# Weight loads of a recommendation tower cut into pieces and moved in time

### Which function is being tuned?

```python
e = jnp.stack([tbl_0[ids[:, 0]], ..., tbl_31[ids[:, 31]]], axis=1)   # [2048, 32, 256]
dots = jnp.einsum('bnd,bmd->bnm', e, e)
z = dots[:, iu, ju]                       # upper triangle, 496 columns
h = jnp.concatenate([z, dense_ctx], axis=1)
h = jnp.maximum(h @ W_top1 + b_top1, 0.0) # 512 x 512
h = jnp.maximum(h @ W_top2 + b_top2, 0.0) # 512 x 256
y = h @ W_top3                            # 256 x 1
```

### What does the change do?

`w1_last_sb` moves from `parts` to a new tensor `room`, which also holds `stage` and `rest`; to make place, the row numbers are added in place in `ids`. The plain W1 goes in eight pieces of 256 KB, one per tile after the packing of tiles 2 to 9. W1 goes in five pieces and W2 in four, each issued once TensorE has transposed one more pair, 14 to 22. The `want` load for tile 2 goes ahead of them.

```diff
-        rows = sb("rows", [P, NG], I32)
-        stage = sb("stage", [P, 2, VT // 2 * D])
-        rest = sb("rest", [P, VT // 2 * D])
+        room = sb("room", [P, NJP * H1])
-        flat_parts = parts[:, :, :, :, :].rearrange("p i f v d -> p (i f v d)").bitcast(F32)
-        w1_last_sb = flat_parts[:, 0:NJP * H1].rearrange("p (j n) -> p j n", j=NJP)
+        stage = room[:, 0:VT * D].rearrange("p (i n) -> p i n", i=2)
+        rest = room[:, VT * D:VT * D + VT // 2 * D]
+        w1_last_sb = room[:, :].rearrange("p (j n) -> p j n", j=NJP)
...
+W1_AT = [14, 16, 18, 20, 22]
+W2_AT = [15, 17, 19, 21]
+W1_LAST_FROM = 2
...
-            sp.dma_start(w1_sb[:, :, :], w1).then_inc(consts_loaded, 16)
-            sp.dma_start(w2_sb[:, :, :], w2.rearrange("(k p) n -> p k n", p=P)).then_inc(consts_loaded, 16)
+            sp.dma_start(want[:, 0, :, :], picked_ids[2:3, :].broadcast_to([P, K * P])).then_inc(want_loaded[0], 16)
+            for q in range(min(W1_AT + W2_AT), max(W1_AT + W2_AT) + 1):
+                sp.wait_ge(transposed, q)
+                if q in W1_AT:
+                    j = W1_AT.index(q)
+                    sp.dma_start(w1_sb[:, j, :], w1[:, j, :]).then_inc(consts_loaded, 16)
+                if q in W2_AT:
+                    k = W2_AT.index(q)
+                    sp.dma_start(w2_sb[:, k, :], w2[k * P:(k + 1) * P, :]).then_inc(consts_loaded, 16)
...
-            sp.wait_ge(picked_out, len(pick_order))
-            sp.dma_start(w1_last_sb, w1_last).then_inc(last_loaded, 16)
+                if t == W1_LAST_FROM:
+                    sp.wait_ge(high_kept, 2 * K)
+                    sp.wait_ge(middle_kept, 2 * K)
+                    sp.wait_ge(low_kept, 2 * K)
+                if W1_LAST_FROM <= t < W1_LAST_FROM + NJP:
+                    j = t - W1_LAST_FROM
+                    sp.dma_start(w1_last_sb[:, j, :], w1_last[:, j, :]).then_inc(last_loaded, 16)
...
-                    in_offset=bass.IndirectOffsetOnAxis(ap=rows[:, g:g + 1], axis=0),
+                    in_offset=bass.IndirectOffsetOnAxis(ap=ids[:, g:g + 1], axis=0),
```

More of the change, by code:

```diff
@@ L46 @@
 NQ = -(-NG // PAIR)
+CONSTS = NJ + 4 + 3
 RING = 20
@@ L323, in _ @@
             for t in range(NT - 2):
-                if t + 2 < NT:
-                    if t > 0:
-                        sp.wait_ge(hot_made, picks_until(t))
+                if 0 < t < NT - 2:
+                    sp.wait_ge(hot_made, picks_until(t))
                     sp.dma_start(want[:, t % 2, :, :],
@@ L425, in layer1 @@
                     if t == 0:
-                        pe.wait_ge(consts_loaded, 80)
+                        pe.wait_ge(consts_loaded, 16 * CONSTS)
                     else:
@@ L437, in plain_layer1 @@
                     pe.wait_ge(dots_high, unit_number(t, len(units_of(t))))
-                    pe.wait_ge(last_loaded, 32)
+                    pe.wait_ge(last_loaded, 16 * (NJP + 1))
                     if t < LAST:
@@ L562, in _ @@
             dve.wait_ge(first_ids_loaded, 16)
-            nc.vector.tensor_tensor(rows[:, 0:STARTS[1]], ids[:, 0:STARTS[1]], base[:, 0:STARTS[1]], ALU.add).then_inc(rows_ready, 1)
+            nc.vector.tensor_tensor(ids[:, 0:STARTS[1]], ids[:, 0:STARTS[1]], base[:, 0:STARTS[1]], ALU.add).then_inc(rows_ready, 1)
             nc.vector.memset(wide[0:Q, :, 0, :], 0.0).then_inc(wide_zeroed, 1)
             dve.wait_ge(ids_loaded, 32)
-            nc.vector.tensor_tensor(rows[:, STARTS[1]:], ids[:, STARTS[1]:], base[:, STARTS[1]:],
+            nc.vector.tensor_tensor(ids[:, STARTS[1]:], ids[:, STARTS[1]:], base[:, STARTS[1]:],
                                     ALU.add).then_inc(rows_ready, 1)
@@ L626, in relu1 @@
                 if t == 0:
-                    act.wait_ge(consts_loaded, 80)
+                    act.wait_ge(consts_loaded, 16 * CONSTS)
                 for b in range(KH):
```

### What does the profiler show before the change?

How to read it: one execution, slowest core, us unless ns; L and a number is a source line. 1 busy time by engine, 2 the same in 40 slices (tenths; PEclk the granted TensorE clock), 3 DMA queues, 4 the chain that set the end, 5 groups by cost and what they waited for, 6 DMA issues and landing times.

```text
span 587.0 us, 30022 instructions
## 1 busy us (share of the span) xinstructions
PE 541.9 (92%) x13536; PEld 502.8 (86%) x13536; DVE 310.2 (53%) x1064; ACT 273.5 (47%) x636; POOL 421.3 (72%) x447
## 2 busy tenths in 40 slices
PE   1768799999999899999999999999999989999797
PEld 1667699999989799998998989999989979998697
DVE  2987645536465544646365364655366364652431
ACT  2675436254454524545363445546253453625352
POOL 6777777777777777777777777777777777777700
PEclk9798899999999999999999999999999999999899
DMA  6786433434443343433434343443434344337300
GB/s 185 241 282 202 121 107 111 124 106 123 112 117 111 110 122 106 125 110 110 119 111 123 105 126 109 117 114 110 122 106 126 108 111 119 109 109 251 110 13 1
DMA packets 27619, 72.56 MB, mean 124 GB/s; under 512 B 8622, under 2 KB 11610, under 8 KB 27236
## 3 DMA queue, kind: packets, MB, share of 16 engines
q0 software_dynamic: 21120, 57.70, 34.2%
q1 hardware_dynamic: 6084, 12.71, 7.1%
q10 hardware_dynamic: 288, 0.23, 0.1%
HBM read 69.89 MB, written 0.01 MB: 119 GB/s over the span
## 4 chain that ended last, share of the span: by engine, by line
PE 82%; POOL 9%; issue 6%; DMA 2%; ACT 1%; DVE 0%
PE pick_ps L415 31%; PE gram_ps L398 16%; PE tr_ps L377 15%; PE mlp_ps L430 10%; POOL emb L363 9%; PE mlp_ps L454 4%; PE mlp_ps L446 2%; PE mlp_ps L461 1%; DMA emb<-tables,rows 1%; PE tr_ps L446 1%; ACT xt L272 0%; ACT h L629 0%; DMA base<-table_base 0%; DVE wide L297 0%; ACT wide L297 0%
## 5 line engine op out<-in xcount | busy, mean ns | idle before, releaser
L363 POOL DMA_INDIRECT emb<-tables,rows x440 | 420.5, 956 | 135.5 <-issue 128.6
L415 PE MATMUL pick_ps<-hot,parts 128*128 128x128 bf16 x3456 | 210.9, 222 | 3.8 <-DVE hot L535 3.7
L415 PEld LDWEIGHTS pick_ps<-hot,parts 128*128 128x128 bf16 x3456 | 199.1, 99 | 7.3 <-issue 4.2
L272 DVE COPY xt<-tr_ps 128x512 f32<-128x512 f32 (+1 forms) x128 | 81.7, 653 | 163.2 <-PE tr_ps L377 162.6
L377 PE MATMUL tr_ps<-ident,emb 128*128 128x128 f32 x880 | 129.7, 280 | 30.9 <-issue 17.2
L535 DVE TENSOR_SCALAR hot<-want,row_of 128x128 bf16<-128x128 uint16 x576 | 101.6, 273 | 84.1 <-PE pick_ps L415 83.6
L377 PEld LDWEIGHTS tr_ps<-ident,emb 128*128 128x128 f32 x880 | 98.2, 143 | 36.3 <-issue 32.6
L616 ACT COPY xt<-pick_ps 128x256 f32<-128x256 f32 x72 | 44.3, 615 | 174.1 <-PE pick_ps L415 173.5
L398 PEld LDWEIGHTS gram_ps<-xt 128*32 128x32 f32 x8192 | 94.3, 110 | 34.6 <-issue 29.7
L398 PE MATMUL gram_ps<-xt 128*32 128x32 f32 x8192 | 114.5, 200 | 7.1 <-issue 4.0
L272 ACT COPY xt<-tr_ps 128x512 f32<-128x512 f32 (+1 forms) x128 | 79.6, 642 | 82.6 <-PE tr_ps L377 81.1
(11 more groups left out here) (35 smaller groups left out, 127.2 us busy)
## 6 DMA issues: line engine op xcount, KB each, us to landing
emb<-tables,rows POOLq DMA_INDIRECT x440
stage<-picked SPq DMA_DIRECT2D x10, 512.0 KB, 3.9
want<-picked_ids SPq DMA_DIRECT2D x15, 160.0 KB
parts<-w_last SPq DMA_DIRECT2D x1, 2048.0 KB, 8.6
w_sb<-w SPq DMA_DIRECT2D x1, 1280.0 KB
w_sb<-w SPq DMA_DIRECT2D x1, 512.0 KB
dots<-low SPq DMA_DIRECT2D x14, 30.0 KB
out<-y SPq DMA_DIRECT2D x16, 0.5 KB
```

The lines of the kernel that those rows point to most:

```text
L272: return copy(here.rearrange("p h s (a f) -> p a h s f", f=nf), src)
L363: nc.gpsimd.indirect_dma_start(out=emb[:, g % RING, :], out_offset=None, in_=tables, in_offset=bass.IndirectOffsetOnAxis(ap=rows[:, g:g + ...
L415: last = nc.tensor.matmul(pick_ps[:, h, :], parts[:, i, f, v, h * P:(h + 1) * P], hot[:, n % 2, v, :], start=(v == 0 and i == 0), stop=(v ...
```

### How long did it take before?

| what | value |
|---|---|
| time, median of 3 (lowest to highest) | 588.36 us (586.17 to 588.77) |
| profiled execution: its own time, and its span | 588.79 us, 587.0 us |
| TensorE busy (PE) | 541.9 us, 92% |
| GpSimd busy (POOL) | 421.3 us, 72% |
| VectorE, ScalarE busy | 310.2 us, 273.5 us |
| ten loads of tables, 512 KB each, issued | from 2.15 us to 38.80 us |
| W1 (1280 KB) and W2 (512 KB) issued | at 38.85 and 39.33 us |
| plain W1 (2048 KB) issued; issue to landing | at 532.81 us; 8.6 us |
| first and last gather on GpSimd | 3.23 and 556.62 us |
| one gather on GpSimd, and the idle time before it | 0.95 us and 0.30 us as a rule |
| last pair transposed, first L377 matmul | 568.51 us |

### What was predicted before the run?

From about 65 us TensorE's chain of waits bounds the kernel, GpSimd's gather issue beside it without slack. 1.0 us sure plus 4.3 us at somewhat over one half gives about 3.4 us: 588.36 to 585.0 us, 8 in 10 within 582.0 to 588.8.

### Did it help?

New time over old: 0.9972, so close to no change.

The change takes 586.21 us (median of 20 runs, 584.68 to 588.62) against 587.92 us before (20 runs): a ratio of 0.9972, 95% interval 0.9962 to 0.9982. That is 1.7 us less; the interval spans 1.1 to 2.2 us. The profiled execution has a span of 585.6 us (before 587.0 us).

The account below looks back on a forecast made before the run.

Parts of the forecast that it names:

- the second stand: At 552.57 us TensorE stands 1.92 us inside a group of products; taken for instructions fetched late behind the load, as likely as not.
- The clock: After the 552.57 us stall the clock falls to 0.83 over 13 us, costing about 2.4 us; probably stays up without the stall.
- The start: Between 40 and 50 us, spreading W1 and W2 gains 0, as TensorE still waits for gathers at 61.39 us.
- The named danger: Pieces at pairs 19 to 22 delay the 61.39 us gather; TensorE's unbroken run starts 1 to 2 us later, total 590.5 us.
- The eight pieces in tiles 2 to 9: The 256 KB pieces of the plain W1 cost a gather about 1 us each, which the ring should hide.
- faster by over 0.5%, its likeliest class: Whole kernel: faster by over 0.5% had chance 0.50, within 0.5% 0.39, slower 0.11.
- The sure 1.0 us: Without the 2 MB load issued at 532.81 us, TensorE's stand of 1.01 us behind a late gather goes, for sure.
- the stall and its clock: Near the end, the 1.92 us stall and about 2.4 us of slow clock: 4.3 us at somewhat more than one half.

### Why was the prediction right in direction and too large in size?

**The main cause: the 2 MB load at the end made a gather late.** The prediction put 1.0 us on this as certain. It held: with that load taken out of the kernel before and nothing put in its place, the time fell from 587.77 to 586.59 us (ratio 0.9976, 0.9956 to 0.9995), and the changed kernel beside it took 586.61 us. With the load put back into the changed kernel the gain was gone (ratio 1.0017, 0.9996 to 1.0037). The gather is seen in the traces: the second of the two that TensorE needed next took 7.57 us from issue to landing behind the load (534.07 to 541.64 us) and 2.93 us without it, and TensorE went on 0.06 us after it had landed. The stretch from the first twenty matmuls of layer 1 after the last pick to layer 2 takes 12.55 and 12.56 us with the load and 11.23 to 11.35 us without, so 1.2 to 1.3 us: the stand of 0.95 to 1.01 us before one pair, and the time that two pairs gain by being transposed together. This lies inside the 1.1 to 2.2 us of the measured gain. The Trainium skill, "DMA: Bandwidth & Descriptors", under "Issuing engines are not separate DMA queues", says that transfers started by SyncE and GpSimd run on the same engines and interleave; the trace agrees, as this gather of GpSimd was issued 1.26 us after SyncE's load and landed 0.2 us after the load's 8.6 us were over.

**The step that failed: the second stand, "instructions fetched late behind the load".** The prediction gave somewhat more than one half to 4.3 us: 1.92 us of stall near 552 us and 2.4 us of half clock behind it, both to go with the load. (It called the reading as likely as not, and yet entered it at more than one half.) They did not go. The stall is 2.13 us in the changed kernel and 2.63 us in the kernel before without any late load, each time after the same 114 of 128 small matmuls. Late instructions they are, but not late because of the load: 64 instructions put in at the start of the stream moved the stall out of this group into two others, a whole number of instruction packets apart. In the changed kernel the packet in question moves only from 551.43 to 552.39 us, when the group has been running since 549.92 us, and in all nine such stalls on record TensorE went on 1.3 to 1.5 us after the packet. The first 114 matmuls, 228 instructions with their weight loads, last 1.77 us. That so dense a burst outruns the fetch is the likely reading; why the packet starts no earlier stays open, and thinning the burst out was not tried. Density alone does not do it: the next group of 128 in the same kernel ran through in 1.30 us, with the packet before it moved 3.1 us ahead. What told against the load could have been read beforehand: it had landed by about 541.4 us (532.81 us and 8.6 us), eleven microseconds ahead of the stall.

**The clock.** The prediction expected it to stay up if the stall went. In the one trace where the stall had left this group, that of the kernel with 64 instructions more, the granted clock is 1.00 from 545 to 558 us. That agrees, but does not show that the stall alone brings it down: in the changed kernel it was at 0.50 from 551.30 us on, and the stall began at 551.69 us. As the stall stayed, the clock fell to its lower level of 1.2 GHz in the changed kernel as well (granted 0.50), and the first sixteen matmuls of the plain layer took 2.89 us (3.64 us before, 3.50 us in the kernel before without the load, 1.95 us at full clock).

**The start.** The prediction counted 0 for W1 and W2 in pieces, since TensorE waits for gathers at the pace of their issue at 61 us anyway. That held: with the pieces of W1 and W2 kept and the late load put back the ratio was 1.0017 (0.9996 to 1.0037). TensorE did 8.22 us of work from 40 to 50 us in place of 6.74 us, and still took up its unbroken run, in which it hardly waits, at 66.27 us in place of 65.45 us. The named danger, pieces that delay that run, is real but small: over eight traces it starts at 65.77 to 67.23 us with the pieces and at 65.42 to 65.78 us without. It did not last: at the end of the last pick both sorts stand at about the same time (531.48 to 534.00 us and 532.44 to 532.77 us).

**The eight pieces in tiles 2 to 9.** The prediction expected the ring of 20 gathers to hide them, and no price shows: without any load of the plain W1 the changed kernel had a ratio of 0.9970 (0.9947 to 0.9992) to the kernel before, against 0.9972 with the pieces. From the start of the unbroken run to the end of the last pick, four traces with the pieces take 465.0 to 467.0 us and four without them 466.7 to 467.3 us.

So the 585.0 us of the prediction was 1.2 us low, and faster by over 0.5%, its likeliest class, did not come: the measured gain is 0.28%. The sure 1.0 us was nearly all there was to gain, 1.2 to 1.3 us. The term that was mis-sized is the stall and its clock, 2.4 us in the sum (somewhat more than half of 4.3 us), which the load did not cause. The result lies inside the stated range, but that range was wide enough to hold no gain at all.

### What carries over to other kernels?

Here a big load late in the kernel cost only what one gather behind it held up, 1.2 to 1.3 us of the 8.6 us it took; look for the wait that ends on such a gather, and move the load to where a ring has slack. Spreading loads over a stretch that is paced by the issue of something else gave nothing here, however full the DMA engines were. Before a stall is laid to a transfer, compare when that transfer landed with when the stall began, and see whether the stall sits at the same instruction in another run without it.

### What did the runs show of the hardware?

A stall of TensorE in the middle of an accumulation group, with no semaphore between, can be the instruction stream: 1.64 to 2.63 us, always after the same matmul, in the kernel before, the changed kernel (two traces) and four variants of them, and elsewhere (0.98 and 2.50 us) once the stream was shifted by 64 instructions. It can be told by the instruction packet: in these nine stalls TensorE went on 1.3 to 1.5 us after one had moved. The Trainium skill, "Runtime: NRT & Kernel Launch", under "Instruction fetch mechanics", says that instructions come in 16 KiB blocks of 256 and that crossing a block boundary is mostly hidden. The size agrees (1.75 MB in 107 packets). The hiding agrees for most of the kernel: from 85 to 530 us these small matmuls of the changed kernel stood without a wait six times, 0.5 us at most and 2.2 us in all. It does not in groups of 128 in a row at the end, where up to 2.63 us lay bare. The half clock near the stall comes on top: sixteen matmuls of 1.95 us took 2.79 to 3.75 us in the seven traces that have it.
